# Row maxima in quarters of the TensorE array over 64 queries, with the shift rows turned earlier and a copy moved to VectorE

### What is the reference?

```python
xn = _layernorm(x, axis=-1)
qkv = (xn @ w_qkv).reshape(B, S, 3, heads, head_dim)
Q, K, V = apply_rope(qkv[:, :, 0]), apply_rope(qkv[:, :, 1]), qkv[:, :, 2]
attn = einsum('bqhd,bkhd->bhqk', Q, K) * head_dim ** -0.5
attn = softmax(where(causal, attn, -1e9))
s = einsum('bhqk,bkhd->bqhd', attn, V).reshape(B, S, dim) @ w_proj + b_proj
h = silu(xn @ wg.T) * (xn @ wu.T)          # wg, wu, wd: integers / 127, hidden 384
out = x + s * silu(h @ wd.T)
```

### Which lines change?

The tiles of maxima work in quarters of the array (64 rows x 64 columns): the two heads of a row half go to the upper and lower 64 partitions of the result, and one block now holds 64 queries against the keys up to their end, so that eight widths of 64 to 512 keys are packed into the same five tiles. The mask products become one per quarter. VectorE reduces one block at a time. The score products of the exponentials are made in two halves of 64 keys each. There are 96 shift rows of 64 queries for 48 of 128; they are turned by six products with the identity into fp32 for two transposes. Each row tile's shift DMA has a semaphore of its own, and the second is waited for ahead of the second score tile. In a step the turn goes ahead of the values' first products, and the split on GpSimd ahead of the second causal select, not the last. The first half's sums are copied by VectorE in every batch, where before ScalarE did this in all but the last. The diff, cut to its core:

```diff
 M_TILES = 5
+M_PARTS = 8
+MT_ROWS = ROW_TILES * SHIFTS * 2 * M_PARTS
+M_HELD = ((7,), (6, 0), (5, 1), (4, 2), (3,))
 RING = 3
 O_BANK = 7
-PREPARED = 12
+PREPARED = 8
...
-        pick, fall = sb("pick", [P, 2, P], bf16), sb("fall", [P, 2, HALF], bf16)
+        pick, fall = sb("pick", [P, 2, HALF], bf16), sb("fall", [P, 2, HALF], bf16)
         PT = sb("PT", [P, 2, GH, 1280])
         Vb = sb("Vb", [P, TB, 2, GH, 2, 32])
-        rmax, rmid = sb("rmax", [P, 2, ROW_TILES, 2, TB]), sb("rmid", [P, GH * TB])
-        msp, mT = sb("msp", [P, P], bf16), sb("mT", [3 * GH * TB, 2, P], bf16)
+        rmax, rmid = sb("rmax", [P, 2, ROW_TILES, M_PARTS]), sb("rmid", [P, ROW_TILES * M_PARTS])
+        msp, mT = sb("msp", [P, MT_ROWS + M_PARTS], bf16), sb("mT", [MT_ROWS, 2, HALF], bf16)
         rl = sb("rl", [P, TB, 8])
...
-            if t < 2:
-                return [(0, t, 3)]
-            if t < 4:
-                return [(0, t - 2, 2), (384, t - 2, 0)]
-            return [(0, 0, 1), (256, 1, 1)]
+            return [(sum(HALF * (n + 1) for n in M_HELD[t][:at_]), m) for at_, m in enumerate(M_HELD[t])]
         def diagonals(bank_, t):
-            if t < 2:
-                return bank_[:, 384:512].rearrange("p (n k) -> p n k", n=1)
-            if t < 4:
-                return bank_[:, 256:512].rearrange("p (n k) -> p n k", n=2)
-            return bank_.rearrange("p (n c) -> p n c", n=2)[:, :, P:2 * P]
+            first = M_HELD[t][0]
+            blocks = bank_.rearrange("p (n k) -> p n k", k=HALF)
+            return blocks[:, first:first + 1, :] if len(M_HELD[t]) == 1 else blocks[:, first:M_PARTS:M_PARTS - 1 - first, :]
...
                     first = HALF * r + SHIFT_ROW
-                    sp.dma_start(QA[first:first + SHIFTS, g % NG, :, :].rearrange("a h (i q) -> a (h i) q", q=P),
-                                 mT[24 * r:24 * r + 24, g % 2, :]).then_inc(shift_in[g % 2], 16)
+                    sp.dma_start(QA[first:first + SHIFTS, g % NG, :, :].rearrange("a h (m q) -> a (h m) q", q=HALF),
+                                 mT[MT_ROWS // 2 * r:MT_ROWS // 2 * (r + 1), g % 2, :]).then_inc(shift_in[g % 2][r], 16)
...
                 wait_apart(pool, red_done, b * (M_TILES * NG) + M_TILES * (g + 1), pool_prep, PREPARED)
-                top = rmax[:, g % 2, :, :, :].rearrange("p r h i -> p r (h i)")
+                top = rmax[:, g % 2, :, :]
                 mid = rmid[:, :].rearrange("p (r m) -> p r m", r=ROW_TILES)
-                part = [msp[:, 0:3 * GH * TB].rearrange("p (r a m) -> p r a m", r=ROW_TILES, a=3)[:, :, a, :]
+                part = [msp[:, M_PARTS:].rearrange("p (r a n m) -> p r a n m", r=ROW_TILES, a=3, n=2)[:, :, a, 0, :]
                         for a in range(3)]
...
-                    if j == 2 and exists(b, g + 2):
+                    if j == 3 and exists(b, g + 2):
                         shift_parts(b, g + 2)
...
-                wait(act, shift_in[g % 2], b * 64 + 32 * ((g - 2) // 2 + 1))
-                nc.scalar.activation(mT[:, g % 2, :], src[0:3 * GH * TB, 0:P // 2].bitcast(bf16),
+                for r in range(ROW_TILES):
+                    wait(act, shift_in[g % 2][r], b * 32 + 16 * ((g - 2) // 2 + 1))
+                nc.scalar.activation(mT[:, g % 2, :], src[0:MT_ROWS, 0:HALF],
                                      ACT.Copy).then_inc(mt_copied, 1)
...
-            def copy_o(b, half):
-                wait(act, pv_done, b * (4 * NG) + 8 * half + 8)
-                wait(act, staged, b * 32 + 16 * half)
-                if isinstance(b, int) and b == 0 and half == 0:
-                    act.wait_ge(last_roped, 1)
+            def copy_o(b):
+                wait(act, pv_done, b * (4 * NG) + 16)
+                wait(act, staged, b * 32 + 16)
                 nc.scalar.activation(OS[:, :], bank[O_BANK][:, :], ACT.Copy).then_inc(o_copied, 1)
...
                     wait(dve, msp_ready, b * NG + g - 1)
-                top, src = rmax[:, g % 2, :, :, :], src or m_ps[(M_TILES * g + t) % 2]
-                if t < 4:
-                    if t < 2:
-                        last = nc.vector.tensor_reduce(top[:, :, t, 3], src[:, :, :], AX.X, ALU.max)
-                    else:
-                        nc.vector.tensor_reduce(top[:, :, t - 2, 2], src[:, :, 0:384], AX.X, ALU.max)
-                        last = nc.vector.tensor_reduce(top[:, :, t - 2, 0], src[:, :, 384:512], AX.X, ALU.max)
-                else:
-                    last = nc.vector.tensor_reduce(top[:, :, :, 1], src[:, :, :].rearrange("p r (h k) -> p r h k", h=2),
-                                                   AX.X, ALU.max)
+                top, src = rmax[:, g % 2, :, :], src or m_ps[(M_TILES * g + t) % 2]
+                for col, m in max_blocks(t):
+                    last = nc.vector.tensor_reduce(top[:, :, m], src[:, :, col:col + HALF * (m + 1)], AX.X, ALU.max)
                 last.then_inc(red_done, 1)
...
-            def copy_late_half():
-                dve.wait_ge(pv_done, (B - 1) * (4 * NG) + 8)
-                dve.wait_ge(staged, (B - 1) * 32)
-                nc.vector.tensor_copy(OS[:, :], bank[O_BANK][:, :]).then_inc(o_last, 1)
+            def copy_first_half(b):
+                wait(dve, pv_done, b * (4 * NG) + 8)
+                wait(dve, staged, b * 32)
+                if isinstance(b, int) and b == 0:
+                    dve.wait_ge(last_roped, 1)
+                nc.vector.tensor_copy(OS[:, :], bank[O_BANK][:, :]).then_inc(o_first, 1)
...
                         invert_sums(b - 1)
-                if g == 2 and not later and b == B - 1:
-                    copy_late_quarter(2)
-                    copy_late_half()
-                    copy_late_quarter(3)
+                if g == 2 and exists(b, g):
+                    if not later and b == B - 1:
+                        copy_late_quarter(2)
+                    copy_first_half(b)
+                    if not later and b == B - 1:
+                        copy_late_quarter(3)
                 if g == 3 and not later and b == B - 1:
...
                     return
-                wait_free(pe, b, "exp", g, k)
-                if k == 0:
-                    wait(pe, shift_in[g % 2], b * 64 + 32 * (g // 2 + 1))
+                wait_free(pe, b, "exp", g, k, apart=True)
+                if k < ROW_TILES:
+                    wait_apart(pe, shift_in[g % 2][k], b * 32 + 16 * (g // 2 + 1), idf_in, 16)
                 rows = ROWS + SHIFTS
                 for col, h, j in exp_blocks(k):
                     at_row = HALF * (h % 2)
-                    last = nc.tensor.matmul(at("exp", g, k)[:, col:col + S - P * j],
-                                            KA[at_row:at_row + rows, g, h // 2, P * j:P * (j + 1)],
-                                            QA[at_row:at_row + rows, g, h // 2, P * j:S],
-                                            start=True, stop=True)
+                    for f in range(2):
+                        key = P * j + HALF * f
+                        last = nc.tensor.matmul(at("exp", g, k)[HALF * f:HALF * (f + 1), col:col + S - P * j],
+                                                KA[at_row:at_row + rows, g, h // 2, key:key + HALF],
+                                                QA[at_row:at_row + rows, g, h // 2, P * j:S],
+                                                start=True, stop=True)
                 last.then_inc(e_done, 1)
             def max_tile(b, g, t, dst=None):
                 if not exists(b, g):
                     return
                 n = b * (M_TILES * NG) + M_TILES * g + t
-                wait(pe, red_done, n - 1 if dst is None else n)
+                wait_apart(pe, red_done, n - 1 if dst is None else n, idf_in, 16)
                 slot = g % NG
                 if t == 0:
-                    wait(pe, aug_in[slot], (b + g // NG) * 32 + 32)
+                    wait_apart(pe, aug_in[slot], (b + g // NG) * 32 + 32, idf_in, 16)
                 dst = dst or m_ps[(M_TILES * g + t) % 2]
-                for f in range(2):
-                    for r in range(ROW_TILES):
-                        rows = slice(HALF * r, HALF * (r + 1))
-                        out = diagonals(dst[:, r, :], t)[:, :, HALF * f:HALF * (f + 1)]
-                        nc.tensor.matmul(out, pick[rows, f, :], fall[rows, 0:out.shape[1], :], start=(f == 0),
-                                         stop=False, skip_group_check=True)
-                for col, h, i in max_blocks(t):
-                    for r in range(ROW_TILES):
-                        last = nc.tensor.matmul(dst[:, r, col:col + P * (i + 1)],
-                                                QA[HALF * r:HALF * r + ROWS, slot, h, P * i:P * (i + 1)],
-                                                KA[HALF * r:HALF * r + ROWS, slot, h, 0:P * (i + 1)],
+                quarters = [(r, h, slice(HALF * r, HALF * (r + 1)), slice(HALF * h, HALF * (h + 1)))
+                            for h in range(2) for r in range(ROW_TILES)]
```

(51 more changed lines are left out.)

### What does the profiler show before the change?

How to read it: one execution, slowest core, us unless ns; L and a number is a source line. 1 busy time by engine, 2 the same in 40 slices (tenths; PEclk the granted TensorE clock), 3 DMA queues, 4 the chain that set the end, 5 groups by cost and what they waited for, 6 DMA issues and landing times.

```text
span 316.9 us, 10650 instructions
## 1 busy us (share of the span) xinstructions
PE 305.2 (96%) x3463; PEld 163.7 (52%) x3463; DVE 269.2 (85%) x385; ACT 249.7 (79%) x503; POOL 192.5 (61%) x369
## 2 busy tenths in 40 slices
PE   5999999999899999999999999999999999999995
PEld 5576567376374645444555445545544545445332
DVE  4989858688887999999999989999999999999314
ACT  2677874555445799999899898999999989999962
POOL 6313462445621289988856865875685685595682
PEclk9999999999999999999999999999999999999999
DMA  7910678617521634553664573464255353351122
GB/s 208 257 36 0 166 181 252 162 39 200 150 51 44 163 100 116 158 131 102 184 162 96 173 204 92 108 183 119 57 151 147 80 152 94 106 164 54 43 68 68
DMA packets 39042, 39.78 MB, mean 126 GB/s; under 512 B 6966, under 2 KB 28902, under 8 KB 39014
## 3 DMA queue, kind: packets, MB, share of 16 engines
q1 hardware_dynamic: 38870, 39.35, 46.8%
q10 hardware_dynamic: 144, 0.07, 0.1%
HBM read 20.43 MB, written 18.58 MB: 123 GB/s over the span
## 4 chain that ended last, share of the span: by engine, by line
PE 81%; DVE 5%; SPq 5%; issue 3%; DMA 3%; ACT 2%; POOL 1%; POOLq 0%; DVEq 0%
PE o_ps L1146 23%; PE bank L1100 13%; PE m_ps L1123 12%; PE m_ps L1119 6%; PE bank L1044 5%; PE m_ps L1063 4%; PE m_ps L1070 4%; SPq L331 2%; PE m_ps L1080 2%; PE o_ps L1070 2%; PE m_ps L1078 2%; PE bank L1087 2%; PE bank L1063 2%; PE bank L1170 2%; DMA QK<-scratch 1%
## 5 line engine op out<-in xcount | busy, mean ns | idle before, releaser
L754 ACT ACTIVATE PT<-bank 128x512 f32<-128x512 f32 x320 | 167.2, 602 | 12.4 <-PE bank L1100 10.7
L519 POOL TENSOR_SCALAR_AFFINE_SELECT PT<-PT 128x512 f32<-128x512 f32 x128 | 79.2, 634 | 41.2 <-ACT PT L754 41.2
L1100 PE MATMUL bank<-QK 51*128 51x384 bf16 (+3 forms) x512 | 97.2, 298 | 1.2 <-ACT PT L754 0.7
L1146 PE MATMUL o_ps<-PT,Vb 128*32 128x512 f32 (+3 forms) x1024 | 88.4, 441 | 0.2 <-issue 0.2
L866 DVE TENSOR_REDUCE rmax<-m_ps 128x2 f32<-128x1024 f32 x64 | 75.6, 1220 | 6.2 <-PE m_ps L1123 5.6
L1123 PE MATMUL m_ps<-QK 48*128 48x384 bf16 (+3 forms) x512 | 75.3, 296 | 0.0
L868 DVE TENSOR_REDUCE rmax<-m_ps 128x2 f32<-128x768 f32 x64 | 61.0, 954 | 5.2 <-PE m_ps L1123 4.7
L1100 PEld LDWEIGHTS bank<-QK 51*128 51x128 bf16 x512 | 39.4, 94 | 36.7 <-ACT PT L754 24.7
L1119 PE MATMUL m_ps<-fall,pick 64*128 64x128 bf16 (+1 forms) x640 | 56.2, 208 | 1.6 <-DVE rmax L866 0.8
L471 POOL TENSOR_TENSOR parts<-rest,parts 128x1024 bf16<-128x1024 f32 (+1 forms) x8 | 19.8, 2472 | 35.2 <-ACT parts L670 35.2
L1119 PEld LDWEIGHTS m_ps<-fall,pick 64*128 64x128 bf16 x640 | 28.3, 94 | 24.2 <-issue 9.4
(11 more groups left out here) (125 smaller groups left out, 387.6 us busy)
## 6 DMA issues: line engine op xcount, KB each, us to landing
QK<-scratch SPq DMA_DIRECT2D x64, 192.0 KB, 3.7
stage<-ropc SPq DMA_DIRECT2D x14, 256.0 KB, 2.0
scratch<-parts SPq DMA_DIRECT2D x8, 384.0 KB, 3.9
scratch<-parts SPq DMA_DIRECT2D x16, 192.0 KB, 3.8
scratch<-parts SPq DMA_DIRECT2D x24, 128.0 KB, 2.5
scratch<-parts SPq DMA_DIRECT2D x8, 256.0 KB, 3.6
FT<-stage SPq DMA_DIRECT2D x7, 256.0 KB, 3.6
SU<-rstage SPq DMA_DIRECT2D x7, 256.0 KB, 3.3
```

The source lines that it names most:

```text
L519: nc.gpsimd.affine_select(out=blk, in_=blk, compare_op=ALU.is_ge, fill=0.0, base=0, pattern=[[0, GH], [1, P]], channel_multiplier=-1).then ...
L754: nc.scalar.activation(dst, src, ACT.Exp, scale=SCALE).then_inc(exp_done, 1)
L1100: last = nc.tensor.matmul(at("exp", g, k)[:, col:col + S - P * j], KA[at_row:at_row + rows, g, h // 2, P * j:P * (j + 1)], QA[at_row:at_ro ...
L1146: last = nc.tensor.matmul(bank[O_BANK][32 * c:32 * c + 32, P * j:S], Vb[:, j, half, c, gl, :], PT[:, gg % 2, c, KEY_COL[j]:KEY_COL[j] + S ...
```

### How fast was the old version?

| | |
|---|---|
| time, median of 3 (lowest to highest) | 318.34 us (318.27 to 318.64) |
| the profiled execution's own time | 318.96 us |
| its span in the profile | 316.9 us |
| granted TensorE clock, mean | 0.999 of full speed |
| TensorE (PE) busy | 305.2 us, 96% |
| VectorE (DVE) busy | 269.2 us, 85% |
| ScalarE (ACT) busy | 249.7 us, 79% |
| GpSimd (POOL) busy | 192.5 us, 61% |
| exponentials, 128x512 | 320, mean 602 ns |
| ScalarE's copy of the value sums, 128x512, from 150 to 250 us | 7, mean 612 ns |
| GpSimd's causal select, 128x512 | 128, mean 634 ns |
| chain that ended last, by engine | PE 81%, DVE 5%, DMA issue 5%, ACT 2% |

### Did it help?

Slower: a run takes 4.7% more time than it did.

The kernel after the change takes 333.3 us (333.26 to 333.56), 318.41 us before: a ratio of 1.047, interval 1.045 to 1.049. It is 15 us slower. The span of the profiled execution is 331.6 us, the granted clock stays at full speed.

A forecast was written before the change was run, and what follows sets the result against it. Three engines were called nearly full; the bound was a loop from last reduction to third tile, 3.1 us, plus 3.1 us of reductions: 6.2 us a step for 6.33. Over some 26 steps that saves 3 us: 315.3 us, range 310.5 to 320.5.

The forecast's parts named there:

- eight reductions of 4608 elements: VectorE, maxima of one group: eight reductions instead of seven, 4608 elements instead of 5120, 6.0 us for 6.38, 0.37 less.
- The copy on VectorE: VectorE takes over ScalarE's copy: about 0.65 us once in four steps, 0.16 a step, leaving net 0.2 us gained.
- ScalarE has less to do: ScalarE gives up the copy of the first half's sums, which took 0.61 us there.
- quarters run side by side: TensorE issues more but smaller products; if quarters overlap, it loses the half-empty mask products, some 0.4 us a step.
- the expected gain of 0.4 us a step on TensorE: TensorE saves some 0.4 us a step by losing half-empty mask products, if quarters run side by side.
- the turn ahead of the values makes TensorE stand still for up to 0.8 us: TensorE idles up to 0.8 us at the turn; the values come behind it, ahead of the third tile of maxima.
- a step takes 6.2 us: Third tile of maxima 3.1 us after the last reduction, then 3.1 us of reductions: 6.2 us instead of 6.33.
- The way to the other side: Stall at the turn delays ScalarE's exponentials 0.7 us and starves TensorE: step 6.45 us, kernel 321.5 us; chance slower 0.27.
- the ring: Ring of three banks, through which the stall at the turn would also starve TensorE in the slower case.

### Why was the prediction wrong?

The measured outcome is 333.3 us for 318.4, and its main cause is one line: the turn of the shift rows stands ahead of the values' products on TensorE. With this line put back, the changed kernel took 323.8 us; put into the kernel before by itself, it made that 342.5 us. TensorE waits there for the split of the maxima on GpSimd (0.64 us without a weight load and 0.35 us without a product in the step read), then runs 1.06 us of values products that used to fill the wait, and ScalarE (0.81 us) and VectorE (0.52 us) stand idle behind it. The rest, by differences of runs and if the parts add up: TensorE's waits in instructions of their own 4.6 us (323.3 for 318.6 us with nothing else changed), the other parts of the quarters under 2 us more (325.1 us with both), and the copy moved to VectorE with the earlier split some 1 us at most to the good. With the 9.5 us of the turn they make the 15.

The prediction was 315.3 us, with 310.5 to 320.5 as its range. Step by step:

- That eight reductions of 4608 elements take 6.0 us a group for 6.38: right, the eight means add up to 6.00 us (those that follow at once overlap by some 80 ns: the last five, 3.41 us by their means, take 3.08). The copy on VectorE was put at 0.65 us and takes 0.69. Neither shortened the step, as VectorE waits for 15.0 us in 100.
- That ScalarE has less to do: right, 5.55 us busy a step for 5.85 (40.7 and 46.3 us in 50, at 6.82 and 6.32 us a step). It was worth at most 1 us, since ScalarE waits for score tiles: it stood idle for 17.9 us in 100 ahead of its exponentials, and for 5.7 before the change.
- That quarters run side by side: right, a tile's first and second products of maxima start together, and the stretch from the fourth score tile to the values lasts 1.52 us, much as with whole products (1.47). But the expected gain of 0.4 us a step on TensorE did not come: with the turn put back TensorE is full (49.97 us busy in 50) at 6.52 us a step, for 6.32 before. The price of the waits was put at nothing, though the diff shows them: some 17 extra instructions a step, and 0.13 us a step in the run with them alone.
- That the turn ahead of the values makes TensorE stand still for up to 0.8 us: right as a bound, 0.64 us without a weight load and 0.35 us without a product in the step read. It was read from a step that is not a steady one: there the values start at 187.73, after the split's end at 187.70, and do not fill the gap as was said. In the steady step at 205 us they do, from 206.72, with the split's end at 207.52.
- That nevertheless a step takes 6.2 us: this is the step that failed. It was worked out as a loop: from the last reduction by way of split, turn and values to the third tile of maxima 3.1 us, then 3.1 us of reductions. The loop is there, and its second part is right (3.08 us). The first was mis-sized. It takes 3.75 us in the step read: 1.39 to the split's end, 0.30 to the turn's weights, 0.33 to the values, 1.00 to the fourth score tile and 0.73 to the third tile's reduction. In the mean of the 21 steps from 150 to 290 us it takes 3.66; in the steady step of the kernel before it took 2.46. And 3.75 with 3.08 make 6.83 us, the measured step.
- The same sum left TensorE out as a limit. Its row showed 50.0 us busy in 50, so it already set the pace, and with the turn put back it needs 6.52 us a step. So even a loop of 6.2 us would not have given a step of 6.2.
- The way to the other side was named rightly (the stall starves ScalarE and, through the ring, TensorE), but put at 6.45 us a step and 321.5 us for 6.82 and 333.3, and held to be the less likely one. Its 321.5 us even lay outside the stated range.

A rival that fell: that the added and narrower products make up the loss. Beyond the waits that come with them they are left with under 2 us. Whole score products in the changed kernel, 512 fewer, made it 345.0 us, 12 us slower still, but that run also put two widths side by side, which by itself costs.

### What carries over to other kernels?

In an in-order engine that is full, work that covers a latency (here 1.06 us of products over a split of 1.2 us on another engine) is part of the schedule: before moving a wait ahead of it, count the time from the wait's release, not the length of the moved instructions (0.24 us here). A gain on an engine that shares the pace with a fuller one is worth nothing until the fuller one gains too, so find which engine has no idle row in the steady stretch, and price every added instruction there. If products are made narrower in one part of an interleaved stream, make their neighbours as narrow.

### What did the runs show of the hardware?

- Products of 64 and of 128 columns, both on 64 rows, hardly overlap when they alternate. Halving only the scores cost 25.7 us, leaving only the scores whole beside quartered maxima 12 us; with one width both kinds interleave. The Trainium skill, page TensorEngine Tiling (Array Packing), section Key Properties, states: "Changing tiling mode (not just tile) drains the TensorE". The trace agrees, with starts 0.31 to 0.35 us apart at each change of width where products of one width start together.
- Four quarters of 64 x 64 run side by side: the four mask products and four products of 512 columns of a first tile start at 205.56 and 205.61 and take 0.22 and 0.39 us as groups, where two products of 512 columns and width 128 take 0.38 to 0.40 us before the change.
- A wait in an instruction of its own on TensorE is not free on a full engine: nothing but these waits took the kernel from 318.6 to 323.3 us.
- A reduction from the banks costs 283 ns for 128 elements a partition and 1224 ns for 1024, 1.05 ns an element and some 0.15 us at the start; the six lengths in between lie on that line within 20 ns.
